# Slot rows loaded in five parts, and linear attention whose biases are folded into shifted weights with a constant-1 feature

## The edit

The slot rows are loaded by five DMAs of 3, 6, 10, 10 and 10 tiles, each with a semaphore of its own, and TensorE waits for a part only ahead of its first tile. GpSimd no longer waits for the load. In attention the last of the 128 normalised features is replaced by a constant 1. A normalised row sums to zero, so the last feature is minus the sum of the others: the weights are multiplied with a matrix (`shift`) that subtracts the last row of the weight from each other row, and the last row becomes the bias. The `+ 1` of the features is folded in too, so the exponential is taken of the product minus 1, of 512 columns at once, and the minimum with 1 and the maximum with the product follow in one VectorE instruction. The bias of the output projection is added to the expert bias `b2`, since each token's two gates sum to 1.

```diff
@@ -49,6 +49,7 @@
 OUT_CHUNKS = 8
+LOADS = (0, 3, 9, 19, 29, MOE_TILES)
 EPS = 1e-5
...
@@ -86,19 +87,17 @@
         QF = sb("QF", [P, 2, NC, NJ * P])
-        NBIAS = FEAT + 2 * D
-
+        XA = sb("XA", [P, 2, NJ, D])
         FOLD = W1h[:, :, :, :].rearrange("p e c a -> p (e c a)").bitcast(f32)[:, 0:2 * FEAT].rearrange(
             "p (a n) -> p a n", a=2)
-        B_REST = W1l[:, :, :, :].rearrange("p e c a -> p (e c a)").bitcast(f32)[:, 0:NBIAS]
+        V_FOLD = W1l[:, :, :, :].rearrange("p e c a -> p (e c a)").bitcast(f32)[:, 0:D]
         RB = EK[:, 0, :]
         WT = EK[:, 1, 0:2 * P]
-        BK_REP = EK[:, 1, 2 * P:3 * P]
+        BV_ROW = EK[:, 1, 2 * P:3 * P]
 
         XTR = EQ[:, :, :].rearrange("p c n -> p (c n)").rearrange("p (u n) -> p u n", u=2)
         KFflat = KF[:, :, :, :].rearrange("p a b c -> p (a b c)")
         QFflat = QF[:, :, :, :].rearrange("p a b c -> p (a b c)")
-        B_REP = KFflat[:, 0:NBIAS]
 
...
@@ -108,8 +107,9 @@
         Hs = QFflat.bitcast(f16).rearrange("p (u s n) -> p u s n", u=2, s=2)
-        BIAS3 = sb("BIAS3", [P, NBIAS], bf16)
-        pick3 = sb("pick3", [P, P], bf16)
+        bo_rep = sb("bo_rep", [P, D])
+        shift = sb("shift", [P, P])
+        last_row = sb("last_row", [P, P])
         WqR_hi, WqR_lo = sb("WqR_hi", [P, FEAT], f32r), sb("WqR_lo", [P, FEAT], f32r)
...
@@ -265,7 +264,8 @@
             slots = rows_dram.rearrange("(t p) w -> p t w", p=P)
-            sp.dma_start(SLOT_ROWS[:, 0:MOE_TILES * SUB, :], slots[:, 0:MOE_TILES * SUB]).then_inc(s_load, 16)
+            for i, (a, b) in enumerate(zip(LOADS, LOADS[1:])):
+                sp.dma_start(SLOT_ROWS[:, a * SUB:b * SUB, :], slots[:, a * SUB:b * SUB]).then_inc(s_load[i], 16)
 
...
@@ -293,12 +293,18 @@
 
-            for t in (ident, upper, ones, pick3, ones32, bd_mask, head_mask, VA):
+            for t in (ident, upper, ones, ones32, bd_mask, head_mask, VA, XA):
                 nc.gpsimd.memset(t[:], 1.0)
             link(nc.gpsimd.memset(PREFILL[:], 0.0))
             nc.gpsimd.memset(PREFILL[:].bitcast(i32)[:, :, D], NO_ROW).then_inc(s_pre, 1)
             keep(ident[:], ALU.is_equal, 0, [[1, P]], -1)
             link(nc.gpsimd.tensor_copy(identh[:], ident[:]))
+            link(nc.gpsimd.memset(last_row[:], 0.0))
+            link(nc.gpsimd.memset(last_row[0:1, P - 1:P], 1.0))
+            link(nc.gpsimd.memset(shift[:], -1.0))
+            keep(shift[:], ALU.is_equal, 1 - P, [[0, P]], 1)
+            link(nc.gpsimd.tensor_tensor(shift[:], shift[:], ident[:], ALU.add))
+            nc.gpsimd.memset(shift[:, P - 1:P], 0.0).then_inc(s_shift, 1)
 
...
@@ -308,10 +314,6 @@
 
-            for row in (0, 64, 96):
-                V3 = pick3[row:row + 32, :]
-                keep(V3, ALU.is_equal, 0, [[0, P]], 1)
-            keep(pick3[32:64, :], ALU.is_gt, 0, [[0, P]], -1)
             nc.gpsimd.iota(rank8[:], pattern=[[-1, E]], base=E, channel_multiplier=0,
...
@@ -324,20 +326,15 @@
             pool.wait_ge(s_early, 16 * 8)
-            G.tensor_copy(BK_REP, spread(bqk_sb[:, 1:2], 1, P))
             G.tensor_tensor(RB.rearrange("p (h m) -> p h m", h=HEADS), spread(R_sb[:].unsqueeze(1), 1, HEADS),
                             spread(head_mask[:].unsqueeze(2), 2, M), ALU.mult).then_inc(s_rb, 1)
 
             pool.wait_ge(s_folded, 1)
             G.tensor_tensor(WqR_lo[:], FOLD[:, 0, :], WqR_hi[:].bitcast(f32), ALU.subtract)
             G.tensor_tensor(WkR_lo[:], FOLD[:, 1, :], WkR_hi[:].bitcast(f32), ALU.subtract)
-            pool.wait_ge(s_folded, 2)
-            G.tensor_tensor(Wv_lo[:], Wv_sb[:], Wv_hi[:].bitcast(f32), ALU.subtract)
-
-            for n in range(2):
-                pool.wait_ge(s_bpart, n + 1)
-                G.tensor_tensor(B_REST, B_REST if n else B_REP, BIAS3[:], ALU.subtract).then_inc(s_brest, 1)
-                pool.wait_ge(s_brest, n + 1)
+            G.tensor_tensor(Wv_lo[:], V_FOLD, Wv_hi[:].bitcast(f32), ALU.subtract).then_inc(s_wlo, 1)
+            pool.wait_ge(s_late, 16 * 3)
+            G.tensor_tensor(b2_sb[:], b2_sb[:], spread(bo_rep[:].unsqueeze(1), 1, E), ALU.add).then_inc(s_b2, 1)
             pool.wait_ge(s_gates, 1)
...
@@ -349,7 +346,6 @@
             ids = SLOT_ROWS[:].bitcast(i32)
-            pool.wait_ge(s_load, 16)
             for t in range(MOE_TILES * SUB):
...
@@ -367,14 +363,16 @@
             act.dma_start(R_sb[:], bass.AP(rm.tensor, 0, [[0, P // HD], [M, HD], [1, M]])).then_inc(s_early, 16)
-            act.dma_start(B_REP[:, FEAT:FEAT + D], bv.partition_broadcast(P)).then_inc(s_early, 16)
-            act.dma_start(B_REP[:, FEAT + D:NBIAS], bo.partition_broadcast(P)).then_inc(s_early, 16)
+            act.dma_start(BV_ROW[0:1, :], bv.unsqueeze(0)).then_inc(s_early, 16)
+            act.dma_start(bo_rep[:], bo.partition_broadcast(P)).then_inc(s_early, 16)
             act.dma_start(Wo_sb[:], wo).then_inc(s_late, 16)
             act.dma_start(b1_sb[:], b1.rearrange("e (p c) -> p e c", c=HCH)).then_inc(s_late, 16)
             act.dma_start(b2_sb[:].rearrange("p e o -> p (e o)"), b2.rearrange("e o -> (e o)").partition_broadcast(P)).then_inc(s_late, 16)
 
             act.wait_ge(s_wt, 1)
-            nc.scalar.copy(WT, bank[3][:, 0:2 * P]).then_inc(s_wtc, 1)
+            for n in range(2):
+                nc.scalar.copy(WT[:, n * P:n * P + D - 1], bank[3][:, n * P:n * P + D - 1])
+            nc.scalar.copy(WT.rearrange("p (n d) -> p n d", n=2)[:, :, D - 1], bqk_sb[:]).then_inc(s_wtc, 1)
             act.wait_ge(s_var, 1)
...
@@ -396,33 +394,15 @@
                 nc.scalar.copy(WkR_hi[:], bank[5][:])
+                nc.scalar.copy(Wv_hi[:], bank[7][:, 0:D])
                 nc.scalar.copy(FOLD[:, 0, :], bank[4][:])
-                nc.scalar.copy(FOLD[:, 1, :], bank[5][:]).then_inc(s_folded, 1)
-
-            def folded_biases():
-                act.wait_ge(s_fold, 2)
-                nc.scalar.activation(q_bias1[:], bank[6][:, 0:NC], ACT.Identity, bias=ones32[:, 0:1])
-                nc.scalar.activation(q_nbias[:], bank[6][:, 0:NC], ACT.Copy, scale=-1.0)
-
-                nc.scalar.activation(B_REP[:, 0:FEAT], bank[7][:], ACT.Identity, bias=ones32[:, 0:1])
-                act.wait_ge(s_early, 16 * 8)
-                nc.scalar.copy(Wv_hi[:], Wv_sb[:]).then_inc(s_folded, 1)
-
-            def bias_part(n):
-                if n:
-                    act.wait_ge(s_brest, n)
-                rows = slice((0, 64, 96)[n], P)
-                nc.scalar.copy(BIAS3[rows, :], (B_REST if n else B_REP)[rows, :]).then_inc(s_bpart if n < 2 else s_bias, 1)
+                nc.scalar.copy(FOLD[:, 1, :], bank[5][:])
+                nc.scalar.copy(V_FOLD, bank[7][:, 0:D]).then_inc(s_folded, 1)
 
             for g in range(RG):
                 router(g, g % 2)
                 if g == 0:
                     folded_weights()
-                if g == 2:
-                    folded_biases()
-                    act.wait_ge(s_folded, 2)
-                if g in (3, 5, 7):
-                    bias_part(g // 2 - 1)
 
...
@@ -454,14 +434,8 @@
                         wait(act, qf_ready, 2 * b - 1 + h)
-
-                        for c in (2 * h, 2 * h + 1):
-                            last = nc.scalar.activation(EQ[:, c, :], psQ[h][:, (c % 2) * NJ * P:(c % 2 + 1) * NJ * P],
-                                                        ACT.Relu, bias=q_nbias[:, c:c + 1], scale=-1.0)
-                        last.then_inc(s_act, 1)
-                        act.wait_ge(s_act, 2 * b + h + 1)
-                        nc.scalar.activation(EQ[:, 2 * h:2 * h + 2, :], EQ[:, 2 * h:2 * h + 2, :], ACT.Exp,
-                                             scale=-1.0).then_inc(eq_ready, 1)
+                        nc.scalar.activation(EQ[:, 2 * h:2 * h + 2, :].rearrange("p c n -> p (c n)"), psQ[h][:],
+                                             ACT.Exp, bias=neg1[:, 0:1]).then_inc(eq_ready, 1)
                         if h == 0:
...
@@ -560,8 +534,8 @@
 
-            def normalise(tile, dst):
-                return V.tensor_scalar(dst, X[:, ds(tile, 1), :].rearrange("p a d -> p (a d)"),
+            def normalise(tile, dst, n=D):
+                return V.tensor_scalar(dst, X[:, ds(tile, 1), 0:n].rearrange("p a d -> p (a d)"),
                                        mean[:, ds(tile, 1)], rstd[:, ds(tile, 1)], ALU.subtract, ALU.mult)
...
@@ -573,7 +547,7 @@
                     for j in range(NJ):
-                        last = normalise(b * NJ + j, XN[:, parity(b), j, :])
+                        last = normalise(b * NJ + j, XA[:, parity(b), j, 0:D - 1], D - 1)
                     last.then_inc(xn_ready, 1)
...
@@ -614,10 +588,8 @@
                 router(g, g % 2)
-            ring_free(RG)
             rows(0)
             router(RG - 1, (RG - 1) % 2)
-            ring_free(RG + 1)
             rows(1)
...
@@ -649,10 +621,10 @@
                         wait(dve, out_done, b - 1)
-                        for c in (2 * h, 2 * h + 1):
```

(54 more changed lines are left out.)

## What the kernel has to compute

```python
def _kernel_features(x, random_matrix):
    x_proj = jnp.einsum('bhsd,dm->bhsm', x, random_matrix)
    return (jax.nn.elu(x_proj) + 1.0) * INV_SQRT_M
...
    q = (x @ Wq + bq).reshape(B, S, H, hd).transpose(0, 2, 1, 3)      # H = 16, hd = 8, M = 32
    k = (x @ Wk + bk)...;  v = (x @ Wv + bv)...
    q_prime = _kernel_features(q, random_matrix)
    k_prime = _kernel_features(k, random_matrix)
    kv = jnp.einsum('bhsm,bhsd->bhmd', k_prime, v)
    k_sum = k_prime.sum(axis=2)
    out = jnp.einsum('bhsm,bhmd->bhsd', q_prime, kv)
    normalizer = jnp.einsum('bhsm,bhm->bhs', q_prime, k_sum)[..., None]
    out = out / jnp.maximum(normalizer, 1e-06)
    return out.transpose(0, 2, 1, 3).reshape(B, S, D) @ Wo + bo
...
    logits = xf @ Wr + br                       # E = 8 experts, K = 2 of them
    topk_logits, topk_idx = jax.lax.top_k(logits, K)
    gates = jax.nn.softmax(topk_logits, axis=1)
    h = jax.nn.relu(jnp.einsum('td,edh->teh', xf, W1) + b1)      # 128 -> 512
    y = jnp.einsum('teh,eho->teo', h, W2) + b2                   # 512 -> 128
    out = jnp.einsum('te,teo->to', dense_gates, y)
...
xn = _layernorm(x, axis=-1)
x = x + attention(xn) + experts(xn)
```

## Baseline

| | |
|---|---|
| median of 3 runs | 337.73 us (337.68 to 338.23) |
| the profiled execution's own time | 336.13 us |
| its span in the trace | 334.4 us |
| mean granted TensorE clock | 0.93 |
| TensorE busy | 280.6 us (84%) |
| VectorE busy | 269.5 us (81%) |
| ScalarE busy | 190.2 us (57%) |
| GpSimd busy | 166.3 us (50%) |
| the slot rows' load, issue to landing | 20.8 us, 5070 KB |

### One profiled run, no edit

The page is one execution under the profiler, slowest core; times in us unless marked ns, Lnnn a source line. Parts: engine busy times, 40 slices in busy tenths (PEclk is TensorE's granted clock), DMA queues, the critical chain, the costliest instruction groups (busy, mean ns, idle before and its releaser), DMA issues.

```text
span 334.4 us, 8679 instructions
## 1 busy us (share of the span) xinstructions
PE 280.6 (84%) x2782; PEld 261.9 (78%) x2797; DVE 269.5 (81%) x568; ACT 190.2 (57%) x424; POOL 166.3 (50%) x187
## 2 busy tenths in 40 slices
PE   0377999999999999999995989999999999995000
PEld 0157978999999899999995879999999999995000
DVE  1889799799888879888786169999999999997084
ACT  0375487776656477777794076666666666661000
POOL 7132100006777777777000007777787777787300
PEclk9996589999999999999998799999999999999655
DMA  6999800001111111111895000111111111010399
GB/s 184 308 380 295 341 0 2 0 3 41 52 53 56 48 60 49 48 52 52 205 296 131 2 1 35 48 35 45 47 49 45 51 50 40 30 49 15 94 329 331
DMA packets 28901, 33.02 MB, mean 99 GB/s; under 512 B 5169, under 2 KB 20022, under 8 KB 28864
## 3 DMA queue, kind: packets, MB, share of 16 engines
q1 hardware_dynamic: 21552, 23.10, 22.0%
q0 software_dynamic: 4544, 8.47, 7.2%
q10 hardware_dynamic: 2768, 0.96, 1.3%
HBM read 16.64 MB, written 16.79 MB: 100 GB/s over the span
## 4 chain that ended last, share of the span: by engine, by line
DVE 29%; POOL 20%; issue 15%; PE 13%; DMA 11%; ACT 4%; ACTq 2%; SPq 2%; DVEq 1%; POOLq 1%
POOL slot_rows L348 19%; DVE QF L801 11%; DVE QF L799 7%; DMA SLOT_ROWS<-slot_rows 6%; DVE WRAW L831 5%; PE bank L904 4%; PE bank L942 2%; DMA SLOT_ROWS<-expert_results 2%; SPq L274 2%; ACTq L368 2%; DMA KF<-in_L_attn_bo 1%; PE bank L889 1%; DVE XN L564 1%; POOL expert_results L356 1%; PE bank L880 1%
## 5 line engine op out<-in xcount | busy, mean ns | idle before, releaser
L356 POOL DMA_INDIRECT expert_results<-WRAW,SLOT_ROWS x78 | 88.2, 1131 | 65.7 <-DVE WRAW L834 53.5
L348 POOL DMA_INDIRECT slot_rows<-SLOT_ROWS,slot_i x64 | 63.4, 991 | 60.2 <-DVE slot_i L774 41.0
L497 ACT ACTIVATE KF<-bank,b1s 128x256 f32<-128x256 f32 x156 | 61.1, 475 | 39.8 <-PE bank L1059 39.1
L1072 PE MATMUL bank<-W2h,QF 128*128 x312 | 54.9, 219 | 1.6 <-DVE QF L801 1.6
L1073 PE MATMUL bank<-W2l,QF 128*128 x312 | 54.7, 219 | 0.0
L1074 PE MATMUL bank<-W2h,QF 128*128 x312 | 54.7, 219 | 0.0
L942 PEld LDWEIGHTS bank<-VA,KF 128*128 128x128 f32 x256 | 48.4, 199 | 5.5 <-issue 0.7
L801 DVE TENSOR_TENSOR QF<-KF,QF 128x1024 f16<-128x1024 f32 x39 | 47.8, 1225 | 1.4
L1058 PE MATMUL bank<-XTS,W1h 128*128 128x256 f16 x156 | 43.1, 276 | 0.0
L1059 PE MATMUL bank<-XTS,W1h 128*128 128x256 f16 x156 | 43.1, 276 | 0.0
L1057 PE MATMUL bank<-XTS,W1l 128*128 128x256 f16 x156 | 43.1, 276 | 0.0
(11 more groups left out here) (194 smaller groups left out, 677.0 us busy)
## 6 DMA issues: line engine op xcount, KB each, us to landing
slot_rows<-PREFILL SPq DMA_DIRECT2D x20, 260.0 KB, 3.4
SLOT_ROWS<-slot_rows SPq DMA_DIRECT2D x1, 5070.0 KB, 20.8
WRAW<-in_L_ffn_W SPq DMA_DIRECT2D x2, 2048.0 KB, 12.7
SLOT_ROWS<-expert_results SPq DMA_DIRECT2D x16, 256.0 KB, 5.7
X<-in_L_attn_x SPq DMA_DIRECT2D x4, 512.0 KB, 8.2
out<-X SPq DMA_DIRECT2D x8, 256.0 KB, 6.4
expert_results<-WRAW,SLOT_ROWS POOLq DMA_INDIRECT x78
slot_rows<-SLOT_ROWS,slot_i POOLq DMA_INDIRECT x64, 2.3
```

Source lines behind the costliest of these rows:

```text
L348: nc.gpsimd.indirect_dma_start(rows_dram, bass.IndirectOffsetOnAxis(ap=slot_i[:, c:c + 1], axis=0), XS[:, c // NT, c % NT, :], None).then_ ...
L356: nc.gpsimd.indirect_dma_start(y_dram, bass.IndirectOffsetOnAxis(ap=ids[:, t, D:D + 1], axis=0), YT[:, t, :], None, bounds_check=NO_ROW - ...
L497: last = nc.scalar.activation(Hf[:, u, c * TS:(c + 1) * TS], up_bank(u, c), ACT.Relu, bias=b1s[:, ds(e, 1), c:c + 1].rearrange("p a c -> p ...
L1072: mm(to, hl, hi, start=(c == 0), stop=False)
```

## On the chip

Change in run time: -3.2%.

The changed kernel takes 328.15 us (median of 4 runs, 325.77 to 344.83) beside 337.98 us before (median of 4, 337.68 to 339.75). The ratio is 0.9675, 95% interval 0.9569 to 0.9781.

A forecast was written before the change was run, and what follows sets the result against it. TensorE was taken to set the pace in attention and the expert stage. Savings of 9.6 + 2.8 + 1.6 = 14.0 us, less 1.3 us taken back, gave 325.0 us, range 320.5 to 329.5.

The forecast's parts named there:

- The price of the bias matmuls, 9.6 us: Attention on TensorE: removing the bias matmuls saves 0.60 us a step by start-to-start distances, in 16 steps 9.6 us.
- the Relu passes would buy little: Attention: the Relu passes and narrower adds lie on ScalarE and VectorE, which have slack, and buy little themselves.
- The wait for the load, 2.84 us: TensorE's wait before the first transposition of slot rows: goes, as the first load part lands before attention ends; 2.84 us.
- The clock behind the wait, up to 1.6 us: The 15 us behind the wait: without the pause the granted clock of 0.89 stays nearer 1, worth up to 1.6 us.
- What was taken back, 1.3 us: First attention steps (VectorE's routing) and end of attention (VectorE's last split weights, output rows as next wait): 1.3 us less gain.
- The start, counted as nothing: Start of the kernel: folding gains two short matmuls and loses others, counted as nothing.
- The rival named: Altered start keeps TensorE at clock 0.5 for some 30 us more of attention: 15 us or more, near 339 us; slower 0.04.

## Afterwards

### Why the prediction was right, and where its sum was not

325.0 us was forecast, with a range of 320.5 to 329.5; 328.15 us was measured as the median, 325.89 us in the profiled execution. The direction held, and the size within the range. The sum behind them held only in its first parts: one term taken as nothing was a loss of 7.1 us, and what attention and the clock gave was more than forecast.

**The main cause.** Six bias matmuls a step leave TensorE, which sets the pace of attention, and this reaches the end only because the load in parts lets the earlier end of attention through. With six empty matmuls a step put back, and all else of the change kept, attention took 9.7 us more and the kernel 336.27 us, 1.0002 of the time before (0.9960 to 1.0044). With the slot rows loaded by one DMA again, and all else kept, it took 342.61 us, 2% slower than before (1.0157 to 1.0244): the scatters end at about 163.8 us, the load takes 21.04 us, and TensorE waited 6.20 us for it. The split gives something by itself: alone in the kernel before, it took the span of the profiled execution from 334.4 to 328.2 us, 6.2 us less. A longer start took 7.1 us back.

**The price of the bias matmuls, 9.6 us: right as a total.** The prediction took the distance from the start of a bias matmul to the start of the next one, 0.22 us before K and 0.04 us before V and the output, 0.60 us a step. Empty matmuls in their places made attention 9.7 us longer. That 9.6 and 9.7 lie so close is in part luck: a full step became 0.69 us longer (7.89 to 8.57 us), and the first three together only 0.9 us. Their durations in the rows, 0.38 and 0.22 us, would have given 1.64 us a step and 26 us. Attention as a whole became 11.7 us shorter; 2.0 us of that are not the matmuls'. Of these 1.3 us lie in the first three steps, and what they belong to among the wider exponential, the single minimum and maximum and the start of the steps stays open. That the Relu passes would buy little was right: without them, and with empty matmuls in place, a full step took 8.57 us, as before.

**The wait for the load, 2.84 us: right.** The first part, 3 of 39 tiles, was issued at 164.2 us and took 3.3 us, and TensorE did not wait for any part. The wait would have grown without the split, as the prediction said. One reading was off: the scatters did not end at about 158 us, where GpSimd starts the last one (157.96 us), but with its landing at 160.25 us, when the single load began. Attention ended at 173.8 us and not near 168, so the first part had time to spare.

**The clock behind the wait, up to 1.6 us: too small.** It was taken from the mean granted clock of 185 to 200 us, 0.89, and this window leaves out the first 4 us behind the pause, where most of the loss lies: 16 K-V products took 3.60 us before and 1.98 us after. From the first slot rows to the end it is 153.3 us before and 150.3 us after, 2.9 us less; with the split as the only change to the kernel before it was 149.6 us. The kernel before had 0.54 in the six microseconds from 181 us, which by the prediction's own reckoning is 2.8 us (0.46 x 6):

```profile
182.09 3.60 PE L942 MATMUL bank<-VA,KF 128*128 128x36 f32 x16 [0.55 <-issue]
```

```profile
181.00:187.00 6.00, 5.31 (x28) 4.73 (x29) 0.75 (x3) 0.37 (x1) 0.00 (x0) 0.54 0.01 3
```

**What was taken back, 1.3 us: of the right size, by two small parts.** VectorE's last split weights do become the next wait (0.8 us), and its output rows cost two more (0.8 and 0.5 us), where the kernel before had one of 0.7 us: 1.4 us more in all. These lie behind the first slot rows and are already in the 2.9 us. And the first three steps, beside VectorE's routing work, gained 0.9 us by the matmuls where three full steps gained 2.1.

**The start, counted as nothing: the step that failed.** Step 0 opened 7.1 us later, 48.32 instead of 41.18 us. The prediction set the matmuls that the fold gains against those it loses, by number, and did not ask where they stand. Those lost stood behind the first router group, in time that TensorE had to spare (2.00 us idle at 26.16 us). Those gained stand ahead of the router's first transposition, where nothing overlaps them, and run at TensorE's slow pace: 2.0 us for each of the two products with one row, which add the constant 1, as long as a product with 128 rows. Without these two (and so without the + 1 in the result), step 0 opened at 43.83 us, 4.5 us earlier. Most of the rest is GpSimd's: its subtractions and its addition over 1024 elements (2.34 us at 30.84 us) run into VectorE's normalisations, and four of them took 4.04 us instead of 1.12 us while TensorE waited 3.19 us. Without the addition there they took 2.00 us; the kernel before had 2.12 us beside the subtractions. With the addition moved behind the scatters step 0 opened 2.2 us earlier, and with both edits at 41.48 us, where it was before the change. So the 7.1 us are explained but for 0.3 us: 4.5 for the row products and 2.2 for the addition when each is taken alone, 6.8 us for both.

The errors cancelled for the most part, and that is luck. Forecast: 9.6 + 2.8 + 1.6 - 1.3 = 12.7 us. Measured in the spans: 11.7 + 2.8 + 2.9 - 7.1 = 10.3 us. The forecast counts from the median, 337.73 us, while the profiled execution before took 336.13 us, so 325.0 us looks nearer to 325.89 us than the sum was. The rival named, a lower clock at the start that goes on in attention for 30 us, happened in its first half only: the half pace lasted through the whole start, but ended 3 us into attention, at 51.4 us. A start that is longer for other reasons was not among the rivals and should have been.

For the slow pace at the start, the granted clock in the rows misleads. The changed kernel's windows give 1.00, the level of 2.4 GHz, for the stretch in which the two 512-column matmuls of a product took 2.08 us:

```profile
15.00:20.00 5.00, 5.00 (x7) 1.68 (x7) 3.61 (x16) 2.03 (x3) 0.00 (x0) 1.00 1.03 385
```

A pair of that shape in the kernel before, also under 1.00:

```profile
20.98 1.10 PE L894 MATMUL bank<-EK 128*128 128x512 f32 x2
```

So the pace is that of 1.2 GHz, and the record does not have it. In the changed kernel this lasts from 13 to 51 us: four transpositions of the router took 1.09 us each time, and 0.63 to 0.66 us in the kernel before up to 26.16 us. From 28 us the kernel before was at half pace as well, and there the record has it. The windows from 35 to 40 us, first of the kernel before, then of the changed one, where the same four transpositions took 1.11 and 1.09 us:

```profile
35.00:40.00 5.00, 4.79 (x24) 4.69 (x24) 3.98 (x13) 2.56 (x5) 0.34 (x1) 0.50 1.01 392
```

```profile
35.00:40.00 5.00, 5.00 (x26) 5.00 (x26) 4.11 (x15) 2.40 (x5) 0.00 (x0) 1.00 1.00 390
```

So the mean granted clock of 0.93 before and 0.964 after does not say that the changed kernel had the better clock. The pace goes with the row products: all four profiled kernels that have them ran at half pace to the first projections of attention, and the four without them had full pace by 22 us and lost it again by 28. Why is not shown; TensorE was not idle meanwhile, busy in all 5.00 us from 15 to 20 us in the changed kernel. Of the 4.5 us that the removal of the row products gave, about 0.4 us is such pace.

The Trainium skill (TensorE: Matmul & The Clock Gate, Seeing it yourself) warns that the trace's clock events have been seen to be unreliable; by that page the trace agrees, 2.08 against 1.10 us under the same 1.00. The Trainium skill (TensorE: Matmul & The Clock Gate, What's actually happening) has the throttled state as the default one; the first 512-column products agree in both kernels, with 2.08 us for the first pair each.

On the addition: VectorE's four normalisations read one SBUF tensor each, and they took 4.04 us beside GpSimd's work on two inputs against 1.12 us without it. The longest of the four took 2.38 us, as long as the addition with its 2.34 us, and the shortest 0.34 us. The Trainium skill (SBUF — State Buffer, SBUF: two separate sides) says that VectorE, when it works in a mode with two ports or on two SBUF inputs, shares a port pair with GpSimd, which one of them holds for a whole instruction while the other is blocked; the length of the longest normalisation agrees with that, and no run here shows in which mode the normalisations ran.

### What to carry to other kernels

Price a matmul that leaves a full TensorE by the distance between starts in the timeline, not by its duration (0.22 us against 0.38 us here), and expect even that to be a little low (0.60 us a step by the distances, 0.69 us measured). Then ask what will wait next: here the shorter attention reached the end only because the load behind it was split. Price each matmul and each GpSimd operation that a change adds at the start by where it stands in the chain: a product with one row cost as much as one with 128 here (2.0 us each at the slow pace), and VectorE paid for a GpSimd operation beside its work (2.0 us for one addition of 2.34 us). And check the pace of matmuls by a shape that occurs in both kernels rather than by the granted clock alone.

### What the runs showed of the hardware

- The granted clock in the record can say 1.00 while matmuls run at half pace: the pair of 512-column f32 matmuls took 2.08 us at 15.40 us in the changed kernel and 1.10 us at 20.98 us in the one before, both under 1.00.
- TensorE can be busy without a gap and stay at half pace: in the changed kernel it was busy for 5.00 of 5.00 us from 15 to 20 us and ran at half pace up to 51.4 us. Without the two products of one row with 512 columns, four transpositions at 21.73 us took 0.66 us, the full pace.
- A product of one row with 512 f32 columns took as long as one of 128 rows: 2.07 and 2.08 us for the pair of matmuls, at half pace.
- A pause of TensorE cost more than its length: behind 2.84 us of waiting, the stretch from the first slot rows to the end was 2.9 us longer than in the changed kernel and 3.6 us longer than with the split alone.
- A gain at one place can be taken back by the clock at another: with the slot rows reached 2.1 us earlier, a stretch at 0.52 between 175 and 178 us, which the changed kernel did not have, cost 1.9 us. No long wait stood ahead of it (the longest was 0.83 us), so a pause is not the only thing that such a stretch follows.
